# A displaced Gaussian convolution on group-normalised input: idle products in the opening, a shorter chain of offsets, ten steps loaded at once

### Which function is being tuned?

```python
B_, C_, H_, W_ = x.shape                       # 32, 384, 64, 64
g = x.reshape(B_, 32, 12, H_, W_)              # 32 groups
n = (g - mean(g)) / sqrt(var(g) + 1e-5)        # over channels, rows, columns of a group
off_int = round(offset)                        # offset: 48 x 2, eight channels share one
disp = n shifted by off_int (zero outside)     # per position
d = field[None] + (offset - off_int)           # field: 5 x 5 taps
k = exp(-sum(d * d, -1) / (2 * 0.5 ** 2)); k = k / sum(k)
out = x + depthwise_conv(disp, k)              # 5 x 5, padding 2
```

### Which lines change?

Three things are changed. TensorE runs loops of products on a zeroed tile, with their results in unused columns of PSUM, before the first sums, between them and the first row products, and before its loop. The set-up of the offsets is spread over three engines: GpSimd makes the small iotas first and has the constant grid, ScalarE makes the squares of the taps and the spread fractions, and VectorE has fewer and fused operations. SyncE issues ten steps of loads at once instead of eight and holds the other six until the third step's row products are done instead of the first's; the second early sums on VectorE come after the statistics of steps 4 and 5 instead of before them.

```diff
--- before.py
+++ after.py
@@ -34,6 +34,7 @@
 LEAD = 2
 AHEAD = PAIR * (LEAD + 2)
 RING = 4
+FIRST = 10
 BEHIND = 2
 KINDS = R + 1
 TAPS = 5
@@ -93,14 +94,16 @@
         column = sb("column", [P, P // B, B])
         grid_i = sb("grid_i", [P, KINDS, HW], I32)
         grid = sb("grid", [P, KINDS, HW])
...
@@ -170,7 +174,7 @@
         ADDS = 2
         PAIRS = TOTAL // PAIR
         SPARE = 1
-        IOTAS = 2 * LANES + 1 + LANES + 2 * 2
+        IOTAS = 3 * LANES
         FILLS = 2
 
         def run(step):
@@ -194,9 +198,9 @@
                     sync.dma_start(xin[b:P:B, s], x_t[s, b, c]).then_inc(loaded[s], 16)
 
             for s in range(SLOTS):
-                if s == SLOTS // 2:
-
-                    sync.wait_ge(y_done, 1)
+                if s == FIRST:
+
+                    sync.wait_ge(y_done, 3)
                 load(0, s)
             with sync.Fori(1, NSUPER) as c:
                 for s in range(SLOTS):
@@ -211,20 +215,29 @@
 
             for a in range(LANES):
                 rows = slice(32 * a, 32 * a + 32)
-                pool.iota(grid_i[rows, 0:R, :], pattern=[[1, R], [-1, R], [-R, BLOCKS]], base=0,
+                pool.iota(lane_i[rows], pattern=[[0, 1]], base=0, channel_multiplier=1).then_inc(lanes_made, 1)
+                pool.iota(src_i[rows, 0:R], pattern=[[1, R]], base=0, channel_multiplier=R // B).then_inc(lanes_made, 1)
+                pool.iota(src_col_i[rows], pattern=[[0, 1]], base=32 * (a % 2), channel_multiplier=1).then_inc(lanes_made, 1)
+
+            for a in range(LANES):
+                rows = slice(32 * a, 32 * a + 32)
+                pool.iota(grid_i[rows, 0:R, :], pattern=[[1, R], [-1, R], [-R, BLOCKS]], base=int(OUT),
                           channel_multiplier=R // B).then_inc(consts, 1)
-                pool.iota(src_i[rows, 0:R], pattern=[[1, R]], base=0, channel_multiplier=R // B).then_inc(consts, 1)
-                pool.iota(lane_i[rows], pattern=[[0, 1]], base=0, channel_multiplier=1).then_inc(consts, 1)
-            pool.wait_ge(consts, 3 * LANES)
+                pool.iota(grid_i[rows, R:KINDS, :], pattern=[[0, 1], [-1, HW]], base=int(OUT) + 32 * (a % 2),
+                          channel_multiplier=1).then_inc(consts, 1)
+            pool.wait_ge(lanes_made, IOTAS)
+            pool.wait_ge(consts, 2 * LANES)
             pool.iota(column_i[:], pattern=[[0, P // B], [1, B]], base=0, channel_multiplier=0).then_inc(consts, 1)
-            pool.wait_ge(consts, 3 * LANES + 1)
-            for q in range(QP):
-                rows = slice(64 * q, 64 * q + 64)
-                pool.iota(grid_i[rows, R:KINDS, :], pattern=[[0, 1], [-1, HW]], base=0,
-                          channel_multiplier=1).then_inc(consts, 1)
-                pool.iota(src_i[rows, R:KINDS], pattern=[[0, 1]], base=0, channel_multiplier=1).then_inc(consts, 1)
-            pool.wait_ge(consts, IOTAS)
-            pool.memset(mhalf[:, :], -0.5).then_inc(filled, 1)
+            pool.wait_ge(consts, 2 * LANES + 1)
+            pool.tensor_copy(column[:], column_i[:]).then_inc(consts, 1)
+            pool.tensor_copy(grid[:], grid_i[:]).then_inc(consts, 1)
+            pool.wait_ge(filled, 1)
+            pool.wait_ge(consts, 2 * LANES + 3)
+            pool.tensor_scalar(ones[:].rearrange("p (n b) -> p n b", b=B), column[:], image[:, 0:1],
+                               1.0 / (CHUNKS * P // B), ALU.is_equal, ALU.mult).then_inc(filled, 1)
+            pool.tensor_scalar(grid[:, 0:R], grid[:, 0:R], back[:, 0:1], 0.0, ALU.add, ALU.add).then_inc(consts, 1)
+            pool.wait_ge(consts, 2 * LANES + 4)
+            pool.wait_ge(filled, FILLS)
 
             def whole_distances(c):
                 if c is 0:
@@ -236,6 +249,8 @@
                                    ALU.add).then_inc(dist_ready, 1)
 
             def full_distances(c):
+                if c is 0:
+                    pool.wait_ge(fractions, 2)
                 pool.wait_ge(dist_ready, 2 * c + 1)
                 pool.tensor_tensor(t_full[:], t_int[:],
                                    sub5[:, bass.ds(POS * c, POS), :].unsqueeze(3).to_broadcast([P, POS, KINDS, HW]),
@@ -354,11 +369,14 @@
                 own(nc.vector.tensor_scalar(o, i, s1, s2, op0, op1))
 
             def shift_and_fraction():
-                dve.wait_ge(consts, IOTAS)
+                dve.memset(idle[:], 0.0).then_inc(idle_made, 1)
+                for k in range(TAPS):
+                    own(dve.memset(tap_at[:, k:k + 1], float(k - TAPS // 2)))
+                own(dve.memset(mhalf[:, :], -0.5))
+                dve.wait_ge(lanes_made, IOTAS)
                 own(nc.vector.tensor_copy(lane[:], lane_i[:]))
-                own(nc.vector.tensor_copy(column[:], column_i[:]))
-                own(nc.vector.tensor_copy(grid[:], grid_i[:]))
-                own(nc.vector.tensor_copy(src[:], src_i[:]))
+                own(nc.vector.tensor_copy(src[:, 0:R], src_i[:]))
+                own(nc.vector.tensor_copy(src[:, R:KINDS], src_col_i[:]))
                 settle()
                 tsc(half_lane[:], lane[:], 0.5, -0.25, ALU.mult, ALU.add)
                 settle()
@@ -369,14 +387,12 @@
                 own(nc.vector.scalar_tensor_tensor(out=image[:], in0=low[:], scalar=-2.0, in1=lane[:],
                                                    op0=ALU.mult, op1=ALU.add))
                 settle()
+                tsc(back[:], image[:], -float(R // B), 0.0, ALU.mult, ALU.add)
                 own(nc.vector.tensor_copy(same[:, 1:2], image[:]))
                 tsc(same[:, 0:1], image[:], -1.0, 1.0, ALU.mult, ALU.add)
-                tsc(back[:], image[:], -float(R // B), 0.0, ALU.mult, ALU.add)
-                settle()
-                nc.vector.tensor_scalar(ones[:].rearrange("p (n b) -> p n b", b=B), column[:], image[:, 0:1],
-                                        1.0 / (CHUNKS * P // B), ALU.is_equal, ALU.mult).then_inc(filled, 1)
-                tsc(grid[:, 0:R], grid[:, 0:R], back[:, 0:1], 0.0, ALU.add, ALU.add)
+                settle()
                 tsc(src[:, 0:R], src[:, 0:R], back[:, 0:1], 0.0, ALU.add, ALU.add)
+                nc.vector.engine_nop().then_inc(filled, 1)
                 dve.wait_ge(off_loaded, 16)
                 tsc(offc[:], off[:], FAR, -FAR, ALU.min, ALU.max)
                 settle()
@@ -384,26 +400,22 @@
                 settle()
                 tsc(rnd[:], rnd_a[:], -ROUND, 0.0, ALU.add, ALU.add)
                 settle()
+
+                own(nc.vector.tensor_copy(shift5[:, :, 0:R], rnd[:, :, 1:2].to_broadcast([P, POSITIONS, R])))
+                own(nc.vector.tensor_copy(shift5[:, :, R:KINDS], rnd[:, :, 0:1]))
                 own(nc.vector.tensor_tensor(sub[:], offc[:], rnd[:], ALU.subtract))
-                for kind in range(KINDS):
-                    own(nc.vector.tensor_copy(shift5[:, :, kind], rnd[:, :, 1 if kind < R else 0]))
-                settle()
-                for kind in range(KINDS):
-                    own(nc.vector.tensor_copy(sub5[:, :, kind], sub[:, :, 1 if kind < R else 0]))
-                for k in range(TAPS):
-                    tsc(tap[:, k, :], sub[:].rearrange("p n k -> p (n k)"), float(k - TAPS // 2), 0.0, ALU.add, ALU.add)
+                settle()
+                nc.vector.engine_nop().then_inc(taps_sq, 1)
                 own(nc.vector.tensor_tensor(place5[:], shift5[:],
                                             src[:, None, :].to_broadcast([P, POSITIONS, KINDS]), ALU.add))
                 settle()
-                nc.vector.engine_nop().then_inc(taps_sq, 1)
-                tsc(ok_lo[:], place5[:], 0.0, 0.0, ALU.is_ge, ALU.add)
                 tsc(ok_hi[:], place5[:], float(HW - 1), 0.0, ALU.is_le, ALU.add)
                 settle()
-                own(nc.vector.tensor_tensor(valid5[:], ok_lo[:], ok_hi[:], ALU.mult))
-                settle()
-                tsc(far5[:], valid5[:], -OUT, OUT, ALU.mult, ALU.add)
-                settle()
-                own(nc.vector.tensor_tensor(place[:], shift5[:], far5[:], ALU.add))
+                own(nc.vector.scalar_tensor_tensor(out=valid5[:], in0=place5[:], scalar=0.0, in1=ok_hi[:],
+                                                   op0=ALU.is_ge, op1=ALU.mult))
+                settle()
+                own(nc.vector.scalar_tensor_tensor(out=place[:], in0=valid5[:], scalar=-OUT, in1=shift5[:],
+                                                   op0=ALU.mult, op1=ALU.add))
                 settle()
                 nc.vector.engine_nop().then_inc(shifts, 1)
 
@@ -483,8 +495,6 @@
             values(0)
             all_statistics(2)
             all_statistics(3)
-            sums(1, 1, early=True)
-            nc.vector.engine_nop().then_inc(result1_ready, SPARE)
 
             def pair_statistics(c, s, p, reduced):
 
@@ -495,6 +505,8 @@
                         statistics(c + f // STEPS, f % STEPS, part, p if f == s and part == 0 else None)
 
             pair_statistics(0, 4, None, None)
+            sums(1, 1, early=True)
```

(35 more changed lines are left out.)

### What does the profiler show before the change?

How to read it: one execution, slowest core, us unless ns; L and a number is a source line. 1 busy time by engine, 2 the same in 40 slices (tenths; PEclk the granted TensorE clock), 3 DMA queues, 4 the chain that set the end, 5 groups by cost and what they waited for, 6 DMA issues and landing times.

```text
span 1201.8 us, 113371 instructions
## 1 busy us (share of the span) xinstructions
PE 1159.0 (96%) x50224; PEld 1129.6 (94%) x50224; DVE 913.3 (76%) x1338; ACT 792.8 (66%) x915; POOL 970.4 (81%) x1734
## 2 busy tenths in 40 slices
PE   1899999999999999999999999999999999999997
PEld 1899999999999999999999999999999999999997
DVE  7578777777877777877777877777777777877773
ACT  3477667676666676666676666666666766666654
POOL 5488878878887888878878888887888888788874
PEclk9899999999999999999999999999999999999999
DMA  6899999999999999999999999999999999999966
GB/s 211 283 337 350 347 351 349 348 353 345 351 341 348 349 344 351 344 352 346 352 344 344 353 343 347 352 345 351 341 352 347 346 350 350 343 347 345 344 205 209
DMA packets 409760, 402.92 MB, mean 335 GB/s; under 512 B 16529, under 2 KB 409745, under 8 KB 409745
## 3 DMA queue, kind: packets, MB, share of 16 engines
q1 hardware_dynamic: 204944, 201.41, 51.6%
q10 hardware_dynamic: 204800, 201.36, 48.9%
HBM read 201.38 MB, written 201.33 MB: 335 GB/s over the span
## 4 chain that ended last, share of the span: by engine, by line
PE 89%; POOL 3%; issue 2%; ACTq 2%; ACT 1%; POOLq 0%; DVE 0%; DVEq 0%
PE ps L640 58%; PE ps L651 29%; PE ps L632 2%; ACTq L587 2%; POOL t_full L240 1%; ACT ay L541 1%; ACT x L581 1%; POOL norm L301 0%; POOL rstd L285 0%; POOL xin L292 0%; POOL summands L259 0%; POOL summands L261 0%; DVE stats L441 0%; POOLq L54 0%; POOL spread L281 0%
## 5 line engine op out<-in xcount | busy, mean ns | idle before, releaser
L640 PE MATMUL ps<-ay,norm 32*128 32x128 f32 x24608 | 762.0, 276 | 11.8 <-ACT x L581 6.3
L640 PEld LDWEIGHTS ps<-ay,norm 32*128 32x128 f32 x24608 | 723.0, 188 | 21.6 <-issue 13.4
L563 ACT ACTIVATE y<-ps 128x1536 f32<-128x1536 f32 (+1 forms) x256 | 330.2, 1290 | 257.2 <-PE ps L640 257.1
L441 DVE BATCH_NORM_STATS2 stats<-xin 128x6 f32<-128x512 f32 x768 | 487.4, 691 | 0.0
L651 PE MATMUL ps<-ax,y 64*64 64x64 f32 x24576 | 408.9, 220 | 4.4 <-issue 4.4
L651 PEld LDWEIGHTS ps<-ax,y 64*64 64x64 f32 x24576 | 389.4, 135 | 21.7 <-issue 4.6
L469 DVE TENSOR_TENSOR xin<-ps,xin 128x1024 f32<-128x1024 f32 x256 | 313.4, 1224 | 98.4 <-PE ps L651 98.1
L301 POOL TENSOR_SCALAR norm<-xin,rstd,bias 128x768 f32<-128x768 f32 x256 | 260.5, 1020 | 127.3 <-PE ps L640 107.4
L292 POOL TENSOR_TENSOR xin<-x,xin 128x512 f32<-128x512 f32 x256 | 320.3, 1272 | 11.2 <-ACT x L581 10.9
L552 ACT ACTIVATE norm<-xin,bias,rstd 128x768 f32<-128x768 f32 x256 | 261.7, 1022 | 34.9 <-issue 34.3
L581 ACT ACTIVATE x<-ps 128x512 f32<-128x512 f32 x256 | 151.0, 590 | 85.9 <-PE ps L651 85.7
(11 more groups left out here) (54 smaller groups left out, 223.3 us busy)
## 6 DMA issues: line engine op xcount, KB each, us to landing
xin<-in_x_dram SPq DMA_DIRECT2D x512, 384.0 KB, 6.8
out_dram<-xin ACTq DMA_DIRECT2D x512, 384.0 KB, 6.8
off<-in_L_conv_offset_dram SPq DMA_DIRECT2D x1, 48.0 KB, 3.6
```

Source lines behind the costliest of these rows:

```text
L441: nc.vector.bn_stats(stats[:, s // PAIR % RING, s % PAIR, n, :], xin[:, s].rearrange("p (g q) f -> p q f g", g=GROUPS)[:, n]).then_inc(bn_ ...
L563: nc.scalar.activation(y[:, v].rearrange("p k r a m -> p a (k r) m")[:, 0:lanes], ps[:, v, 0:lanes, 0:POS * P].rearrange("p a (n m) -> p a ...
L640: last = nc.tensor.matmul(ps[:, v, a, P * k:P * (k + 1)], norm[rows, v, r, P * k:P * (k + 1)], ay[rows, k, r, :], start=(r == 0), stop=(r ...
```

### How long did it take before?

| what | value |
|---|---|
| median of 3 runs | 1200.35 us (1197.65 to 1202.0) |
| the profiled execution: its time, its span | 1203.69 us, 1201.8 us |
| TensorE matmul busy | 1159.0 us, 96% |
| VectorE busy | 913.3 us, 76% |
| ScalarE busy | 792.8 us, 66% |
| GpSimd busy | 970.4 us, 81% |
| moved by DMA | 402.92 MB, mean 335 GB/s |
| chain that ended last | PE 89%, POOL 3%, issue 2% |

### What did the forecast say?

Past its opening the kernel was taken to be bound by TensorE, so an earlier loop start counts. Terms of 3 + 2.6 + 3.5, about 9 us, gave 1191.0 us, with a range of 1185.5 to 1197.0 us.

### What happened to the run time?

About level: a run takes 0.19% less time than it did.

| | before | after |
|---|---|---|
| median of 20 runs | 1200.89 us | 1197.93 us |
| lowest to highest | 1197.45 to 1203.6 us | 1196.76 to 1201.17 us |
| the profiled execution: its time, its span | 1203.69, 1201.8 us | 1197.39, 1195.6 us |
| TensorE matmul busy | 1159.0 us | 1174.4 us |
| mean transfer rate | 335 GB/s | 337 GB/s |

The medians differ by 3.0 us. The ratio is 0.9981 with a 95% interval of 0.9974 to 0.9987, which is 2.3 us (1.6 to 3.1). So the kernel became faster, by a quarter to a third of the 9 us that were forecast, and the time lies outside the stated range. The spans of the two profiled executions differ by 6.2 us. That is more than the medians, since the profiled one of before lies 2.8 us above its median; the traces tell where time goes, the medians how much.

The account below looks back on a forecast made before the run.

Parts of the forecast that it names:

- The offset chain: Set-up on VectorE before the first distances: offsets finished an estimated 4 us earlier, part given back, 3 us counted.
- The slow first products: TensorE's first 128 products of the loop, 6.23 us where later ones take 3.65: idle products ahead save most of 2.6 us.
- The idle piece of 4.42 us: Unexplained TensorE idle time after the loop's first products: may vanish with the new load order; with slow products behind, 3.5 us counted.
- about 7 us: Early in TensorE's loop: the idle piece of 4.42 us and 64 slow products behind it together; half counted, 3.5 us.
- The transfers: Loads through the whole loop at 348 GB/s, 9.04 us per pair of steps: gain almost nothing, may keep some of 13 us.

### Why was the prediction wrong?

The main cause of the small gain is the first group of idle products: 320 products that ran for 17.4 us in front of the first sum, whose operands were ready at 12.85 us. It started at 18.27, and the 5.4 us went on through the sums, the masks and the statistics to the start of the loop. With 6 passes of that group in place of 10, and nothing else altered, the loop opened 5.2 us earlier (27.21 us in place of 32.36) and the kernel took 0.992 of the time before (0.9898 to 0.9943) in place of 0.9981 (0.9974 to 0.9987); a kernel with all 10 passes on other values, timed in the same rounds as the one with 6, took 0.9966 (0.9954 to 0.9979). With no idle products at all it took 0.9932 (0.9909 to 0.9955).

**The offset chain: "the offsets are finished 4 us earlier", 3 us counted.** The mechanism was right. They were finished 3.8 us earlier, and without idle products the loop opened at 26.92 us instead of 29.43, 2.5 us earlier. In the change itself it opened at 32.36: the 3 us became a loss of 2.9.

**The slow first products: "products kept running ahead of them should save most of 2.6 us".** The first 128 products did take 3.65 us. But this is the step where the prediction failed, by what it left out. It gave the idle products a benefit and no price, in a queue in which the first sum stands behind them. The measured price is the 5.4 us above, twice the benefit. It could have been bounded from rows of the kernel before:

```profile
16.17 0.66 PE L632 MATMUL ps<-summands,ones 32*128 32x36 f32 x8 [16.17 <-POOL summands L261]
```

TensorE was idle until 16.17 us there, and 320 products at the slow pace of that kernel (128 in 6.23 us) are over 15 us by estimate, while with the offsets 4 us earlier the first sums were to be wanted near 12.

**The idle piece of 4.42 us "may vanish", half counted, 3.5 us.** This is a stretch in the first pass of the column products in which TensorE waits for nothing that the profile shows. The direction was right and the size was too small. The "about 7 us" that were halved come out of the rows as 6.3: 4.42, and 1.9 for 64 products that took 3.73 us instead of half of 3.65. In the profiled execution the piece shrank by 3.2 us to 1.25, and the 2.7 us that the slow products behind it had cost went as well (62 and 64 products took 0.96 and 2.01 us where they had taken 1.98 and 3.73, the 0.96 being 62 at the pace of 192 in 2.96). With only the order of the loads changed, the kernel before took 0.9958 of its time (0.9943 to 0.9973); with that order put back, the changed kernel took 1.000 (0.9984 to 1.0015). The piece measured 4.42 and 2.84 us in the two traces with loads beside it and 0.72 to 1.29 us in the six without. So the order of the loads is shown to be behind it; what the piece is was not tested, nor why 4.42 and 2.84 differ. The Trainium skill, Runtime: NRT & Kernel Launch, Instruction fetch mechanics, says that instructions come by transfers and that a taken branch can stall on one; the traces agree so far as the piece comes in the loop's first pass through the column products, once per execution, and instruction transfers run in the same stretch, but no run shows that TensorE waits for it.

**The transfers "may keep some of it".** They kept about 1 us, and the reason given was wrong. The 348 GB/s of the loop was what the loop asked for, not what the queues could do: with ten steps loaded and six late, they ran at 383 GB/s from 50 to 100 us and had caught up before 200. VectorE waited once for the late data, 2.7 us, and the spacing of the early pairs grew by about 1 us once (9.67 us where the next was 8.77). The kernel with six passes gained 9 us over the same transfers, 383 GB/s in the same stretch.

The sum for the profiled executions: the start of the second pair's column products moved from 52.63 to 46.82 us, 5.8 us, which is 2.6 and 0.2 for the fast first products and sum, 3.2 for the idle piece, 2.7 for the pace behind it, less 2.9 for the later start. The end moved by 6.2 us. The medians moved by 3.0. From the start of those column products to its end the span took 1149.2 us before and 1148.8 after, and between 1147.4 and 1151.9 in the eight traces of all kernels, with no order by their openings. So two single traces can differ by some us behind the opening; what part of the loss in the opening varies between executions was not seen.

With the first group short enough the total of 9 us comes out: six passes took 9.3 us less than the before of its rounds, and 128 columns took 0.9922. The forecast was that of a kernel whose idle work ends before real work is ready. Even there the single terms do not come out: in the trace with six passes the earlier start gave 2.2 us where 3 were counted, the fast first products and sum 2.8 for 2.6, and the idle piece with the pace behind it 6.1 for 3.5. These are 11.1 us of one execution, so that the medians meet the forecast is in part luck. Nor do the times show that idle products pay at all: six passes and none have intervals that overlap.

### What carries over to other kernels?

Work that only keeps an engine busy stands in that engine's queue like any other: put its end, at the slow pace it starts with, beside the moment at which the first real operand is ready, and cut it there. Look at the pace of such work in the trace: here only the kernel with idle products in the shape of the real ones ran them fast within the first group. Time the kernel without any, too. A transfer rate seen in the steady loop can be the demand and not the limit when nothing waits for data, so a backlog early in the kernel can be cheap, here one wait of 2.7 us. Loads held back over TensorE's first pass through its loop gained 4 to 5 us here, for a reason that is still open.

### What did the runs show of the hardware?

**During 24 us of idle products of 92 columns the fast pace did not come; during those of 128 columns it did.** From the timeline of the kernel after:

```profile
18.62 7.16 PE L718 MATMUL ps<-idle 32*128 32x92 f32 x128
...
25.52 2.02 PE L658 MATMUL ps<-ay,norm 32*128 32x128 f32 x32
...
27.55 2.02 PE L718 MATMUL ps<-idle 32*128 32x92 f32 x64
```

Products of 32 rows by 92 columns ran from 1.13 to 25.78 us with one sum between them, 54 and 56 ns each, the first group equally long with zeros and with other values, and the fast pace (the 128 real products in 3.65 us, 29 ns each) came only at about 28 us, after the first real products of 128 columns. The third group, of the same form, then took 32 ns each: the form itself can run fast. Which of the products before it raised the pace was not tried apart. Idle products of 128 columns passed from 28 to 40 in windows of one us between 4 and 6 us, and a group of 128 of them later took 3.86 us, 30 ns each. The Trainium skill, TensorE: Matmul & The Clock Gate, Part 1, says that the engine's default state is the throttled one and that activity releases it; the kernel with idle products of 128 columns agrees, and the 24 us of narrow products do not.

**The granted clock in the opening of a trace is to be checked against the pace.** The same stretch of the same products, first in the windows of the kernel before:

```profile
30.00:35.00 5.00, 5.00 (x100) 5.00 (x100) 2.50 (x5) 2.36 (x2) 0.99 (x1) 1.00 0.30 98
```

And in those of the kernel before with only the loads changed:

```profile
30.00:35.00 5.00, 5.00 (x100) 5.00 (x100) 2.48 (x5) 2.37 (x2) 0.99 (x1) 0.50 0.02 3
```

Both ran 100 products in 5 us; one row grants 1.00 (2.4 GHz) and the other 0.50 (1.2 GHz). The count tells the level: 100 products in 5 us in both, against 116 in 3 us later on at a granted clock of 1.00. The Trainium skill, in the same section, warns that such clock events have been observed to be unreliable; the two rows agree.

**Where the idle work ended early, the granted clock fell again.** With idle products of 128 columns TensorE had run fast since 5 us, but was busy for only 1.75 of the 5 us from 23 to 28 us; the granted clock of that window was 0.77 and of the four us behind it 0.50, and the loop's first 128 products took 6.11 us. An early start and fast first products were had together only with the slow 92-column products cut to six passes (27.21 us, 3.65 us).
